# A transformer block on one core: the second norm's rows transposed by VectorE and DMAs instead of TensorE

## What was changed

In the loop, `xn2` is turned by VectorE in 32x32 blocks into the free `gelu` buffer, tile by tile; SyncE writes the blocks with four DMAs a tile to DRAM and reads them back with one DMA a tile into `h2`, which VectorE then scales in place. TensorE's transposes (`rows2_transposed`) leave the loop; the last step keeps them. The gate and residual sum of row tile 1 after the out-projection move from GpSimd to VectorE, and the statistics of tile 1 to the end of the step. The unit `ln2t` leaves the rotation of banks. Some semaphores of the setup are merged.

```diff
-UNITS = ["v0", "v1", "v2", "v3", "ln2t", "qk0", "qk1", "qk2", "qk3", "ff1_0", "ff1_1", "ff1_2", "ff1_3", "qk4", "qk5",
+UNITS = ["v0", "v1", "v2", "v3", "qk0", "qk1", "qk2", "qk3", "ff1_0", "ff1_1", "ff1_2", "ff1_3", "qk4", "qk5",
          "ff2_0", "ff2_1", "qk6", "o0", "o1", "qk7"]
...
+        turned2 = [gelu[:, t, 0:DIM].rearrange("p (f q) -> p f q", q=BLOCK) for t in range(TILES)]
+        features2 = [nc.dram_tensor(f"features2_{t}", (DIM // BLOCK, BLOCK, P // BLOCK, BLOCK), F32, kind="Internal").ap() for t in range(TILES)]
...
+            def sort_features2(t, turned_before, sent):
+
+                sp.wait_ge(turned2_made, turned_before)
+                for g in range(P // BLOCK):
+                    sp.dma_start(features2[t][:, :, g, :].rearrange("f k q -> k f q"),
+                                 turned2[t][g * BLOCK:(g + 1) * BLOCK, :, :]).then_inc(features2_in, 16)
+                sp.wait_ge(features2_in, sent)
+                sp.dma_start(h2[:, :, t * P:(t + 1) * P], features2[t].rearrange("(c j) k g q -> (j k) c (g q)", c=DC)).then_inc(h2_in, 16)
...
             def step(s, has_next=True):
 
                 prev, this, nxt = turns(sp, s)
+                if has_next:
+                    turns2, sent2 = [sp.snap(s * 2 - 1), sp.snap(s * 2)], [sp.snap(s * 128 - 64), sp.snap(s * 128)]
+                    for t in range(TILES):
+                        sort_features2(t, turns2[t], sent2[t])
                 load_res(s, this)
...
                 for t in range(TILES):
                     scores(t, this)
-                rows2_transposed(prev)
                 for u in range(4):
                     project_qk(u, nxt)
...
+            def scale2_in_place(d, arrived):
+                dve.wait_ge(h2_in, arrived)
+                hv = h2[:, :, :].rearrange("p c (b k) -> p c b k", b=NB)
+                nc.vector.tensor_tensor(hv, hv, mod_t[:, SC2, :, bass.ds(d * NB, NB)].unsqueeze(3).to_broadcast([P, DC, NB, SEQ]),
+                                        ALU.mult).then_inc(scaled2, 1)
+
+            def turn_rows2(t, this):
+                dve.wait_ge(xn2_made[t], this.made)
+                apart(dve, dve_passed, this.made)
+                nc.vector.transpose(turned2[t], xn2[:, t, :].rearrange("p (f k) -> p f k", k=BLOCK)).then_inc(turned2_made, 1)
+
+            def second_sum(this):
+
+                gated_sum(1, o_buf, o_biased, gate1, o_gated, x_res, x2, x2_made, this)
...
                 scale1_in_place(dve.snap(s + 1), dve.snap(s * 64))
-                ln2_stats(1, prev)
                 ln2_rows(1, prev)
+                turn_rows2(1, prev)
                 h1_low(0, nxt)
...
-                scale2(dve.snap(s - 1), prev)
+                scale2_in_place(dve.snap(s - 1), dve.snap(s * 32))
                 sums(0, 0, this)
...
                 project_biased(0, this)
                 ln2_stats(0, this)
+                project_biased(1, this)
+                dve.wait_ge(y_made[1], prev.made)
+                second_sum(this)
+                ln2_stats(1, this)
                 ln2_rows(0, this)
-                project_biased(1, this)
+                turn_rows2(0, this)
...
                 attention_sum(0, this)
-                ln2_root(0, this)
-                attention_sum(1, this)
+                for t in range(TILES):
+                    ln2_root(t, this)
```

More of the change, by code:

```diff
@@ L37 @@
 EARLY_BANK.update({"ln1t0": 1, "ln1t1": 0, "qk6": 1, "qk7": 2})
-FIRST_BANK = {"v0": 0, "v1": 1, "v2": 2, "v3": 0, "qk0": 1, "qk1": 2, "qk2": 0, "qk3": 1, "qk4": 2, "o0": 0, "qk5": 1,
-              "qk6": 2, "o1": 1, "qk7": 2}
+FIRST_BANK = {"v0": 0, "v1": 1, "v2": 2, "v3": 0, "qk0": 1, "qk1": 2, "qk2": 0, "qk3": 1, "qk4": 0, "o0": 2, "qk5": 0,
+              "qk6": 1, "o1": 0, "qk7": 1}
 END_BANK = {"ln2t": 1, "ff1_0": 2, "ff1_1": 0, "ff1_2": 1, "ff1_3": 2, "ff2_0": 0, "ff2_1": 1}
@@ L196, in dit_block_kernel @@
         stage_in, small_in, w_hi_made, w_lo_made = sems("stage_in", 3), sems("small_in", 3), sem("w_hi_made"), sem("w_lo_made")
-        filled, ident_made = sem("filled"), sem("ident_made")
+        filled = sem("filled")
         c_exp_made, silu_step, c_t_done = sem("c_exp_made"), sem("silu_step"), sem("c_t_done")
-        silu_t_made, mod_ps, mod_made, gates_made = sem("silu_t_made"), sem("mod_ps"), sem("mod_made"), sem("gates_made")
+        mod_ps, mod_made = sem("mod_ps"), sem("mod_made")
         x_in, xres_in, gate1_in, gate2_in, stored = (sem(n) for n in ("x_in", "xres_in", "gate1_in", "gate2_in", "stored"))
@@ L206, in dit_block_kernel @@
         turned1_made, features_in, h1_in = sem("turned1_made"), sem("features_in"), sem("h1_in")
+        turned2_made, features2_in, h2_in = sem("turned2_made"), sem("features2_in"), sem("h2_in")
         turned_made, written, moved = sem("turned_made"), sems("written", 2), sems("moved", 2)
@@ L275, in sort_features @@
                                      by_chunk[c, :, :, t, :]).then_inc(h1_in, 16)
+            def sort_features2(t, turned_before, sent):
[5 more added lines that the diff above has]
+                sp.dma_start(h2[:, :, t * P:(t + 1) * P], features2[t].rearrange("(c j) k g q -> (j k) c (g q)", c=DC)).then_inc(h2_in, 16)
             def load_res(d, turn):
-                hold(sp, x2_made[1], turn.before)
+                for t in range(TILES):
+                    hold(sp, x2_made[t], turn.before)
                 src = x_v[d] if isinstance(d, int) else x_v[bass.ds(d, 1), :, :, :].squeeze(0)
@@ L331, in _ @@
                 load_small(i)
-            sp.wait_ge(gates_made, 1)
+            sp.wait_ge(mod_made, 5)
             sp.dma_start(gate_rows, gates).then_inc(stored, 16)
@@ L544, in first_step @@
                 project_qk(0, nxt, FIRST_BANK)
-                pe.wait_ge(mod_made, 4)
-                pe.wait_ge(gates_made, 1)
+                pe.wait_ge(mod_made, 5)
                 transpose_probs(0, 0, this)
@@ L623, in last_step @@
                         ff2(t, this, END_BANK, units)
-            pe.wait_ge(ident_made, 1)
+            pe.wait_ge(filled, 4)
             pe.wait_ge(cond_in, 16)
@@ L638, in modulation @@
                 last.then_inc(mod_ps, 1)
-            pe.wait_ge(silu_t_made, 1)
+            pe.wait_ge(silu_step, 3)
             pe.wait_ge(wmod1_in, 16)
@@ L928, in scale2 @@
             def scale2(d, prev, banks=BANK):
-                scale(banks["ln2t"], SC2, h2, ln2t_done, scaled2, d, prev.made)
+                scale(banks["ln2t"], SC2, h2, ln2t_done, scaled2, d, 1)
             def scale_last(t, this):
-                scale(END_BANK["ln2t"], SC2, h2, ln2t_done, scaled2, STEPS - 1, this.made + t, range(t, t + 1))
+                scale(END_BANK["ln2t"], SC2, h2, ln2t_done, scaled2, STEPS - 1, 2 + t, range(t, t + 1))
             def low_part(lo, src, hi, hi_made, made, count, cols=slice(0, TOK)):
@@ L1045, in first_step @@
                 split_low(V_PARTS + 11)
+                project_biased(1, this, FIRST_BANK)
+                second_sum(this)
+                ln2_stats(1, this)
                 ln2_rows(0, this)
-                project_biased(1, this, FIRST_BANK)
+                turn_rows2(0, this)
             def step(s):
@@ L1150, in _ @@
             dve.wait_ge(silu_step, 2)
-            nc.vector.tensor_tensor(silu_flat, s_ps[0][:, 0:DC * BATCH], c_exp, ALU.mult).then_inc(silu_t_made, 1)
+            nc.vector.tensor_tensor(silu_flat, s_ps[0][:, 0:DC * BATCH], c_exp, ALU.mult).then_inc(silu_step, 1)
             first, second = Turn(1, 0), Turn(2, 1)
@@ L1164, in _ @@
             nc.vector.tensor_scalar(scale_bias, scale_bias, 1.0, None, ALU.add).then_inc(silu_step, 1)
-            dve.wait_ge(silu_step, 3)
+            dve.wait_ge(silu_step, 4)
             dve.wait_ge(mod_ps, 1)
@@ L1183, in _ @@
             nc.vector.tensor_tensor(gates, av_ps[1][0:BATCH, :].rearrange("p (g d) -> p g d", g=2), gate_bias,
-                                    ALU.add).then_inc(gates_made, 1)
+                                    ALU.add).then_inc(mod_made, 1)
             ln1_rows(second)
@@ L1262, in step @@
                 shift1(pool.snap(s + 1), nxt)
-                ln2_root(1, prev)
                 shift2(pool.snap(s - 1), prev)
@@ L1305, in _ @@
             nc.gpsimd.affine_select(out=ident[:, :], in_=ident[:, :], compare_op=ALU.not_equal, fill=1.0,
-                                    base=0, pattern=[[-1, P]], channel_multiplier=1).then_inc(ident_made, 1)
+                                    base=0, pattern=[[-1, P]], channel_multiplier=1).then_inc(filled, 1)
             first = Turn(1, 0)
```

## The program it belongs to

```python
mod = silu(c) @ W_mod + b_mod
sh_msa, sc_msa, g_msa, sh_mlp, sc_mlp, g_mlp = jnp.split(mod, 6, axis=-1)
x = x + g_msa * _attention(_modulate(_layernorm(x), sh_msa, sc_msa), W_qkv, W_out, b_out)
x = x + g_mlp * _ff(_modulate(_layernorm(x), sh_mlp, sc_mlp), W1, b1, W2, b2)
# _modulate(x, shift, scale) = x * (1.0 + scale) + shift
# _attention: softmax(q k^T / 8) v per head, then @ W_out + b_out
# _ff: gelu(x @ W1 + b1) @ W2 + b2
```

## Baseline

| what | value |
|---|---|
| median of 3 runs | 665.8 us (665.0 to 665.98) |
| the profiled execution: time, span | 666.81 us, 665.0 us |
| PE, DVE, ACT, POOL busy | 98%, 69%, 47%, 37% of the span |
| granted TensorE clock | full in all slices |
| q1 DMA queue | 98832 packets, 67.21 MB |
| one loop step (chain of waits: 308.08 to 347.40, and on) | 39.32 us |
| last product of the second out-projection, in the step shown | starts 337.61 us, 0.28 us long |
| next qk7, v0 to v3, scores | from 337.73, 339.17, 344.73 us |
| bias 128x256 on DVE | 0.42 us |
| statistics and their aggregate, tile of 128x256 on DVE | 0.43 and 0.18 us |
| normalising a tile of x2 on DVE | 0.41 us |
| gate and sum, tile 1, on POOL | 1.11 and 0.73 us |

### One profiled run, no edit

The page is one execution under the profiler, slowest core; times in us unless marked ns, Lnnn a source line. Parts: engine busy times, 40 slices in busy tenths (PEclk is TensorE's granted clock), DMA queues, the critical chain, the costliest instruction groups (busy, mean ns, idle before and its releaser), DMA issues.

```text
span 665.0 us, 20551 instructions
## 1 busy us (share of the span) xinstructions
PE 648.9 (98%) x8462; PEld 617.1 (93%) x8462; DVE 456.5 (69%) x892; ACT 310.6 (47%) x553; POOL 243.9 (37%) x327
## 2 busy tenths in 40 slices
PE   5999999999999999999999999999999999999997
PEld 5889999999999999999999999999999999999796
DVE  4686866849577594957849486684948759395764
ACT  3465635446263454626435362543626344461632
POOL 2123325343343444334334433433344243433422
PEclk9999999999999999999999999999999999999999
DMA  8544143342414334241433414243241423424101
GB/s 271 160 128 104 59 124 84 126 110 86 119 51 127 90 125 100 74 132 42 142 95 105 102 69 131 66 136 100 95 110 63 122 83 126 110 77 128 34 1 48
DMA packets 98850, 67.46 MB, mean 101 GB/s; under 512 B 55056, under 2 KB 93392, under 8 KB 98832
## 3 DMA queue, kind: packets, MB, share of 16 engines
q1 hardware_dynamic: 98832, 67.21, 34.6%
HBM read 44.25 MB, written 22.94 MB: 101 GB/s over the span
## 4 chain that ended last, share of the span: by engine, by line
PE 92%; DVE 3%; ACT 1%; DMA 1%; POOL 1%; issue 1%; SPq 1%; DVEq 0%; POOLq 0%
PE dense L387 81%; PE scores L387 4%; PE att L387 4%; PE probs_t_ps L387 2%; PE dense L429 1%; DMA qk<-in_L_cond_W_mod_dram 1%; DVE probs L870 0%; PE probs_t_ps L472 0%; DVE row_max L865 0%; DVE h_lo L937 0%; DVE row_sum L876 0%; ACT probs_t L716 0%; ACT att_hi L673 0%; ACT gelu L708 0%; SPq L318 0%
## 5 line engine op out<-in xcount | busy, mean ns | idle before, releaser
L387 PE MATMUL dense<-h_hi,wqkv_hi 128*128 128x256 f32 x512 | 149.3, 292 | 1.1 <-DVE h_lo L937 1.1
L387 PE MATMUL dense<-h_hi,wqkv_lo 128*128 128x256 f32 x512 | 145.8, 285 | 0.0
L387 PE MATMUL dense<-h_lo,wqkv_hi 128*128 128x256 f32 x512 | 145.8, 285 | 0.0
L673 ACT ACTIVATE qk<-dense 128x512 f32<-128x512 f32 x128 | 75.8, 592 | 124.3 <-PE dense L387 121.3
L387 PEld LDWEIGHTS dense<-h_hi,wqkv_hi 128*128 128x128 f32 x512 | 99.1, 194 | 3.1 <-issue 2.1
L387 PEld LDWEIGHTS dense<-h_lo,wqkv_hi 128*128 128x128 f32 x512 | 99.2, 194 | 0.0
L387 PEld LDWEIGHTS dense<-h_hi,wqkv_lo 128*128 128x128 f32 x512 | 99.0, 193 | 0.0
L1215 POOL TENSOR_TENSOR probs<-probs,row_inv 128x512 f32<-128x512 f32 x64 | 74.5, 1184 | 56.9 <-DVE row_inv L878 56.9
L387 PE MATMUL dense<-h_hi,w_hi 128*128 128x256 f32 x256 | 72.8, 284 | 1.9 <-DVE h_lo L937 1.9
L387 PE MATMUL dense<-w_hi,g_hi 128*128 128x256 f32 x256 | 74.0, 289 | 0.0
L387 PE MATMUL dense<-wout_hi,att_hi 128*128 128x256 f32 x256 | 72.5, 283 | 0.0
(11 more groups left out here) (113 smaller groups left out, 1609.7 us busy)
## 6 DMA issues: line engine op xcount, KB each, us to landing
probs_t<-turned_rows SPq DMA_DIRECT2D x112, 128.0 KB, 2.8
gate<-gate_rows SPq DMA_DIRECT2D x64, 128.0 KB, 3.1
turned_rows<-xn SPq DMA_DIRECT2D x14, 512.0 KB, 2.7
turned_rows<-probs SPq DMA_DIRECT2D x14, 512.0 KB, 2.7
x_ln<-in_x_dram SPq DMA_DIRECT2D x18, 256.0 KB, 3.0
x_res<-in_x_dram SPq DMA_DIRECT2D x16, 256.0 KB, 2.7
features<-x_ln SPq DMA_DIRECT2D x60, 64.0 KB, 1.8
h<-features SPq DMA_DIRECT2D x60, 64.0 KB, 2.6
```

Source lines behind the costliest of these rows:

```text
L387: return nc.tensor.matmul(ps, a, b, start=start, stop=stop)
L673: nc.scalar.activation(dst, src, ACT.Copy).then_inc(made, 1)
```

## Forecast, written ahead of the run

TensorE was taken to bound the loop at 39.32 us a step; late h2, net of the saved transposes, adds 0.9 us a step, about 13 us over 14 steps, less a little for smaller DMAs: 676 us, range 660 to 685.

## On the chip

The edit cost 2.6% of the run time.

The kernel after took 683.16 us (median of 4 runs, 682.62 to 683.36) beside 665.89 us for the kernel before on the same chip: a ratio of 1.0257, 95% interval 1.0245 to 1.0269. It is slower by 17.3 us. The profiled execution of it took 683.16 us with a span of 681.4 us, against 665.0 us: 16.4 us more.

The account below looks back on a forecast made before the run.

Parts of the forecast that it names:

- the lateness of h2: VectorE's scaling in each loop step: h2 there at 350.4 instead of 348.58, its low part at 353.95, 1.9 us later.
- TensorE bounds the loop: TensorE, loop step of 39.32 us: removing four transposes (0.41 us) takes off at most about 0.45 us, 6.3 us in all.
- The round trips: SyncE's DMAs for h2, tile 0 then tile 1: writes 3.17 us up to the read, which lands 2.6 us after issue.
- The new DMAs are 32 KB: DMAs added for h2: half the size of those measured, so a little is taken off the forecast loss.
- ff1's wait: TensorE at ff1: h2's low part ready at 353.95, wanted at 352.6; 0.9 us a step more than before.
- ff2 shifts by about as much, so I add nothing: VectorE stands 1.9 us at the scaling, its later gelu splits come later, ff2 shifts about equally: no added loss.
- The sum: Whole loop: 0.9 us a step more, about 13 us over 14 steps, with a little off for smaller DMAs: 676 us.
- The way to the other side: Round trips 0.6 us or more shorter each, hidden behind the qk units: 660 us; faster by over 0.2% given 0.27.

## Looking back

### Why the prediction was right

It forecast slower, 676 us in a range of 660 to 685; the kernel took 683.2 us. The main cause is the one forecast: h2 reaches VectorE too late, as behind its turn stand two write and read round trips that SyncE issues one after the other, and TensorE waits for it at ff1 (1.06 us in the step shown). That 676 comes within 7 us of it is in part luck, as errors cancel: the lateness of h2 was taken too large (1.9 us, measured 1.43), and a second wait (0.42 us a step) and a slow first loop step (4.06 us) were left out. With all DMAs kept but h2 not awaited the kernel took 662.0 us, 21 us less; with only the two tiles' writes put ahead of the reads it took 670.1 us. Point by point:

- **TensorE bounds the loop, and the transposes hold it 0.41 us a step; at most 0.45, or 6.3 us in all, comes off.** The transposes did go, but with them alone left out of the kernel before a step fell by 0.28 us, and the kernel by 3.6 us to 662.7 us. The other 0.13 us TensorE lost again at two PSUM banks, which ScalarE's gelus free no earlier than before (0.04 us at ff1's fourth unit, 0.09 us at qk5). The Trainium skill, "VectorE: DVE Perf Modes", section "The three transpose paths", says that VectorE's transpose gives "a 4×4 grid of independently-transposed 32×32 blocks, not one 128×128 transpose"; this case agrees, as the blocks of a tile needed four writes and a read to be sorted.
- **The round trips.** From the end of the second out-projection to h2 12.5 us were forecast (337.9 to 350.4), and to its scaling 12.12 us came (347.52 to 359.64). The forecast took the scaling, and with it h2's low part, to be 1.9 us late, though its own times give 1.82 (350.4 - 348.58); counted from v0 it was 1.43 us. The writes up to the read took 3.03 and 3.17 us, as the first norm's 3.17. The read's median landing was 2.1 us instead of the 2.6 taken from the first norm's row, though the read of the step shown took about 2.2; smaller writes saved 0.2 us a landing (1.6 us at 32 KB, 1.8 us at 64 KB), but the time from the first write to the read did not shrink. "The new DMAs are 32 KB" holds for the writes alone: the reads are 128 KB, twice those measured. The Trainium skill, "DMA: Bandwidth & Descriptors", section "Rules for kernel authors", says that under 64 KB one pays mostly overhead; these landings agree with it, as half the bytes save a ninth of the time.
- **ff1's wait.** Expected were 1.35 us (h2's low part ready at 353.95, wanted at 352.6); 1.06 us came.
- **"ff2 shifts by about as much, so I add nothing".** This is the step that was mis-sized. ff2 indeed did not wait, but ff1's fourth unit did: VectorE stands 1.35 us at the scaling in its own order, the softmax of tile 1 comes later, then the exponential, the table load of 1.28 us and the first gelu, which holds the PSUM bank. ff1 took 6.18 instead of 5.76 us. The first product of ff1 had 0.37 us of slack (1.43 us of lateness, 1.06 us of wait); the gelu passes the whole lateness on, 18.23 us after v0 instead of 16.79. With h2 not awaited and the same banks the gelu was back at 16.79 us and ff1 at 5.80 us; with the writes ahead of the reads the scaling was 0.26 us late, the gelu 0.28 us, and ff1 took 6.06 us though its first product did not wait. That shows the cause.
- **The sum.** Forecast was 0.9 us a step, about 13 us, and then a little was taken off for the small DMAs, down to 676 us. Steady steps lost 1.12 us on average (14.54 / 13), and the first loop step 4.06 us, which nothing in the forecast held. Its h2 came later still: ff1 waited 3.01 us there and then took 7.32 us, at a lower granted clock. The start and the last step gave 2.2 us back.
- **The way to the other side**, round trips 0.6 us or more shorter each, did not come; but it named the right lever. With both tiles' writes ahead of the reads the scaling came 1.18 us sooner after the first write and the kernel took 670.1 us, and with h2 not awaited 662.0 us, near the 660 named for it.

The second gated sum on VectorE is no part of the loss: put back on GpSimd, the kernel took 700.8 us.

### What to carry to other kernels

Work that leaves a saturated engine pays only as far as its new path is shorter than the work in between. Write that path out from the last input to the first consumer, each DMA with its own issue and landing time, and look whether the issuing engine serialises stages that do not depend on each other: here one reordering of issues was worth 13 us. And where an in-order engine is to wait for a late DMA, follow also what is queued behind that wait, up to the buffers it frees.

### What the runs showed that was not expected

- The first loop step's round trips were longer. Tile 0's writes went out at 64.29 and its read at 68.38, 4.09 us later, and tile 1's took 4.62 us (68.80 to 73.42), against 3.03 and 3.17 us in the steady step. The first norm's sort in the kernel before does the same: 3.98 us the first time (55.33 to 59.31), 3.17 us later. The excess lies in the issuing and not in the landing: SyncE took 2.88 and 3.40 us to issue the four writes of a tile, against 1.81 and 1.95 us in the steady step (1.07 and 1.45 us more, where the whole was 1.06 and 1.45 us longer), and 2.60 instead of 1.81 us in the kernel before. Why the issuing is slower the first time was not tried.
- Behind that wait of TensorE the granted clock fell. Busy time by engine in stretches of the kernel after (us, each engine's busy time and instructions, then clock, DMA share and GB/s):

```profile
76.00:78.00 2.00, 0.28 (x3) 0.08 (x1) 1.93 (x6) 0.37 (x1) 1.44 (x2) 1.00 0.53 182
78.00:80.00 2.00, 0.71 (x6) 0.74 (x7) 2.00 (x4) 1.45 (x4) 2.00 (x2) 1.00 0.00 0
80.00:82.00 2.00, 2.00 (x13) 2.00 (x12) 1.97 (x4) 1.77 (x4) 0.05 (x1) 0.56 0.00 0
82.00:84.00 2.00, 2.00 (x13) 2.00 (x12) 1.88 (x6) 1.94 (x4) 0.83 (x1) 0.59 0.44 178
84.00:86.00 2.00, 2.00 (x19) 2.00 (x18) 1.97 (x3) 0.78 (x2) 1.40 (x2) 1.00 0.22 87
```

TensorE stood for 3.01 us; then the clock was 0.56 and 0.59 for 4 us, that is mostly at the lower of its two levels (1.2 GHz, not 2.4), with 13 products in 2 us instead of 19. ff1 took 7.32 us in that step, 1.14 us more than in the steady one. In the 13 steady steps of the kernel after, with waits of 0.74 to 0.90 us, the clock stayed at 1.00. With the sum back on GpSimd ff1 waited 1.75 to 1.99 us in 13 steady steps: behind two of these waits (1.83 and 1.84 us) the clock fell, to 0.60 over 248 to 252 us and 0.62 over 456 to 460 us, and ff1 took 7.30 and 7.32 us; behind the others it stayed at 1.00 and ff1 took 6.17 to 6.19 us. A wait of the bounding engine can so cost more than its length.
- Taking 0.41 us of transposes out gave a step back only 0.28 us, in two kernels alike (39.04 us with the transposes left out, and with h2 not awaited). The first gelu, which frees a bank, starts 16.8 us after v0 in both as in the kernel before, so TensorE, 0.41 us earlier, waits 0.04 us at ff1's fourth unit and 0.09 us at qk5.
